# Ten products of levels and block scales moved from VectorE to GpSimd, with gathers between them

## The chip, the cores and the metric

The kernel runs on one core of a Trainium2 chip. The metric is the device time of one execution in microseconds, as the median of several runs. The profile is of one further execution.

## The reference, cut to what matters

The block takes x (2 x 1024 x 512), normalises each row, and adds to x an attention product with a block-masked weight and a gated feed-forward layer whose inputs and weights are quantised to FP4 levels and scaled back:

```python
def nvfp4_qdq(x, select_num):
    s = max(max(abs(x)) / (448 * 6), 1e-12)          # one number for the tensor
    xb = (x / s).reshape(..., D // 16, 16)
    sb = clip(max(abs(xb), axis=-1) / 6, 1e-12, 448)  # one scale for each 16 columns
    q = sign(xb / sb) * FP4_LEVELS[digitize(abs(xb / sb), FP4_BOUNDS)]
    dq = (q * sb).reshape(x.shape) * s                # level times block scale
    ...                                               # the last 128 columns are kept as they are

xn = layernorm(x)
xq = nvfp4_qdq(xn[:, up_reorder_index], 128)
wg = nvfp4_qdq(w_gate[:, up_reorder_index], 128)
wu = nvfp4_qdq(w_up[:, up_reorder_index], 128)
h = silu(xq @ wg.T) * (xq @ wu.T)
hq = nvfp4_qdq(h[:, down_reorder_index], 128)
wd = nvfp4_qdq(w_down[:, down_reorder_index], 128)
out = hq @ wd.T * mlp_output_scale + xn @ lr_A @ lr_B
result = x + xn @ (w_attn * mask).T + out
```

The product of the change is `q * sb`. The scale `s` of x needs the largest value over all of x, which needs a maximum over all partitions.

## The kernel before, in words

Each engine has its own program, written out by hand, and the engines are tied together by semaphores that a wait names and an instruction counts up. Each engine takes its instructions in order, so a wait holds everything behind it on that engine.

There are 16 tiles of 128 rows of x and 22 tiles of 128 rows of the gate and up weights, in three chunks of 8, 8 and 6 tiles. All weight tiles and x tiles are first turned on TensorE and stored, and then gathered back from memory in the order of `up_reorder_index` by indirect DMAs that GpSimd issues: `gather_w(c)` is four gathers of 512 KB for weight chunk c, `gather_x(n)` four for a quarter of x.

The stage of the change is the start loop over ten tiles, `START`: weight tiles 0 to 5, x tiles 0 and 1, weight tiles 6 and 7. It is software-pipelined over the engines. For tile i:

- ScalarE copies the gathered columns out (`rows`, line 1518), TensorE turns them (`start_turn`, line 580; x tiles line 685).
- VectorE takes the block maxima of the new tile (line 889), clips them (896), takes reciprocals (901) and scales (911). ScalarE copies the 128 kept columns (`kept`, 1529) and squares (`magic`, 958). VectorE forms the level in two steps (`shifted` 921, `level` 928) and multiplies by the block scale (`dequantised`, line 937).
- TensorE turns the tile back (`start_turn_back`, line 580). It waits for the product (`dq`), for the kept columns and for the low part of the tile before (`lo`).
- ScalarE writes the high half of the result (1523 for weights, 1539 for x), VectorE the low half (1102, 1114).

In one pass of VectorE's loop stand the maxima, clip, reciprocal and scaling of tile i+1, the two level steps and the product of tile i, and the low part of tile i-1. Beside it the loop carries the second half of x (`norm_low`, line 1003), the maxima over x (1015, 1155) and the limits of x (`x_limits`, 1092 on), which wait for the maximum over all partitions. On TensorE the loop also carries the transposes of the remaining tiles (`second_turns`) and the first eight attention tiles (`attn`, twelve matmuls each, lines 589 to 591). Behind it the loops over weight chunks and x tiles begin with `gate_up` (lines 589 to 591 from 114.75 on).

GpSimd before: gathers of all weight tiles, `gather_w(0)`, four maxima over partitions (`overall`, line 446), `gather_x(0)`, `gather_w(1)`, the maximum over x, `gather_x(1)`, and then the products of the tiles behind the first ten, which are on GpSimd already (line 491):

Of the kernel before, what the change touches and what calls it, by code (L numbers as in the profile page):

```python
# [33 lines left out]
def blocks(ap):  # L34
    return ap.rearrange("p (b j) -> p b j", j=BLOCK)
# [7 lines left out]
def spread(ap, nb):  # L43

    return ap.unsqueeze(2).broadcast_to([P, nb, BLOCK])


def ffn_kernel(nc, x, w_attn, mask, w_gate, w_up, w_down, out_scale, lr_a, lr_b, up_index, down_index, out,
# [13 lines left out]
    NBX = QX // BLOCK  # L62
# [4 lines left out]
    CJ = [2 * sum(CT[:c]) for c in range(3)]  # L67
# [10 lines left out]
    START = [("w", j) for j in range(6)] + [("x", 0), ("x", 1), ("w", 6), ("w", 7)]  # L78
    LAST = len(START) - 1
# [6 lines left out]
    with ExitStack() as ctx:  # L86
        def sb(name, shape, dt):
            return ctx.enter_context(nc.sbuf_tensor(name, shape, dt))

        def sem(name):  # L90
# [17 lines left out]
        wt = [RH[:, (NT + CJ[c]) * D:(NT + CJ[c] + 2 * CT[c]) * D].rearrange("p (k n) -> p k n", k=KT)  # L108
              for c in range(3)]
# [67 lines left out]
        uix = sb("uix", [P, KT], I32)  # L177
        dix = sb("dix", [P, FT], I32)
        qa = [sb(f"qa{p}", [P, QX], F32) for p in range(2)] + [side[:, 0:QX]]
        qz = [sb(f"qz{p}", [P, QX], BF16) for p in range(2)] + [side[:, D:D + QX // 2].bitcast(BF16)]  # L180
        qd = [sb(f"qd{p}", [P, D], F32) for p in range(2)] + [side[:, 2 * D:3 * D]]
        outb += [qd[0][:, :]]
        la += [qd[1][:, :]]
        small = [sb(f"small{p}", [P, 3, NBH if p < 2 else NBX], F32) for p in range(3)]
# [37 lines left out]
        s_wmax = sem("weight_row_max")  # L222
# [3 lines left out]
        s_wTs = [sem(f"gate_up_stored{g}") for g in range(6)]  # L226
        s_wTg = [sem(f"gate_up_turned_gathered{c}") for c in range(3)]
# [9 lines left out]
        w_rows = sem("w_rows")  # L237
# [25 lines left out]
        QW, QT, QD, QB = Quant("w"), Quant("x"), Quant("d"), Steps("h")  # L263


        gx, gw1, gos, gwg, gwu, gwd, gh = (scalar() for _ in range(7))
        ax, aw1, aos, awg, awu, awd, ah = (scalar() for _ in range(7))
# [161 lines left out]
        def _(pool):  # L429
# [14 lines left out]
            def overall(n, src, dst):  # L444
                pool.wait_ge(s_amax[n], 1)
                g.partition_all_reduce(dst, src, P, RMAX).then_inc(s_gmax[n], 1)  # L446
# [6 lines left out]
            def gather_w(c):  # L453
                for k in range(KT):
                    gather(wt[c][:, k, :], wt_dram[c], uix[:, k:k + 1], s_wTg[c])

            def gather_x(n):
                pool.wait_ge(s_xst[n], 16 * KT)
                for k in range(KT):
                    gather(x_turned[n][:, k, :], xt_dram[n], uix[:, k:k + 1], s_xg[n])  # L460
# [17 lines left out]
            overall(1, aw1, gw1)  # L478
            overall(2, aos, gos)
            gather_x(0)  # L480
            pool.wait_ge(s_wTs[2], 32)
            pool.wait_ge(s_wTs[3], 16)
            pool.wait_ge(s_wmax, 4)
            gather_w(1)
            overall(0, ax, gx)
            pool.wait_ge(w_rows, CJ[1])
            gather_x(1)

            def dequantised(Z, t, a, scales, nb, dst):
                pool.wait_ge(Z.q, t + 1)  # L490
                g.tensor_tensor(blocks(dst[:, 0:nb * BLOCK]), blocks(a[:, 0:nb * BLOCK]),
                                spread(scales[:, 1, 0:nb], nb), ALU.mult).then_inc(Z.dq, 1)

            def x_scaled_back(t, p):
                if isinstance(t, int) and t < 4:
# [382 lines left out]
        class Tile:  # L878
# [53 lines left out]
            def dequantised(self):  # L932

                self.v.wait_ge(self.Z.q, self.t + 1)
                n = self.n
                if self.k is None:
                    nc.vector.tensor_tensor(blocks(self.dq[:, 0:n]), blocks(self.a[:, 0:n]),
                                            spread(self.sm[:, 1, 0:self.nb], self.nb), ALU.mult).then_inc(self.Z.dq, 1)
                    return
                nc.vector.scalar_tensor_tensor(out=blocks(self.dq[:, 0:n]), in0=blocks(self.a[:, 0:n]), scalar=self.k,  # L940
                                               in1=spread(self.sm[:, 1, 0:self.nb], self.nb), op0=ALU.mult,
                                               op1=ALU.mult).then_inc(self.Z.dq, 1)
# [19 lines left out]
        def _(v):  # L962
# [170 lines left out]
            for i in range(LAST + 1):  # L1133
                now, new = start_tile(i), start_tile(i + 1)
                new.maxima()
                now.shifted()
                new.clip()
                now.level()
                new.inverse()
                if i >= 2:  # L1140
                    n, t = START[i - 2]
                    v.wait_ge((QW if n == "w" else QT).T, t + 1)
                now.dequantised()
                new.scaled()
                if i:
                    start_low(i - 1)
                if i < 4:
                    norm_low(8 + 2 * i)
                    norm_low(9 + 2 * i)
                if i == 1:  # L1150
                    x_max(2)
                if i == 3:
                    x_max(3)
                    v.wait_ge(s_xmx, 4)
                    V.tensor_reduce(ax, amx[:, 0:4], AX.X, ALU.max).then_inc(s_amax[0], 1)
                if i == 4:
                    x_limits()
                    v.wait_ge(s_xsc, 5)
# [623 lines left out]
```

## Time and profile before

| what | us |
|---|---|
| median of 3 runs | 550.27 |
| lowest and highest run | 547.31, 551.69 |
| profiled execution | 553.52 |
| its span, first to last instruction | 551.60 |
| TensorE busy in the span | 482.3 |
| VectorE busy | 399.5 |
| ScalarE busy | 211.1 |
| GpSimd busy | 142.1 |

Times of single instructions are from the span's start. In a timeline row the bracket at the end is the idle time of the engine just before the instruction, with what released it; "issue" is a wait for nothing that the profile shows. Engines are PE (TensorE), DVE (VectorE), ACT (ScalarE), POOL (GpSimd) and SP; POOLq is what GpSimd's sequencer itself executes.

### The profile page before, as it was taken

The page shows a single profiled execution, that of the slowest core. Times are in us where ns is not written, and L with a number is a line of the kernel's source. Part 1 is how long each engine was busy: PE and PEld are TensorE (multiplying, and loading weights), DVE is VectorE, ACT ScalarE, POOL GpSimd, SP SyncE. Part 2 cuts the span into 40 slices and gives each one's busy share as a digit, 9 for nine tenths or more (in the row PEclk, how much of TensorE's full clock was granted, in tenths as well). Part 3 has the DMA queues.
Part 4 walks back from the last instruction along what each step waited for, and adds up shares of the span by engine and source line. Part 5 has one row for each costly group of instructions (what it writes and reads, how often), then busy time and mean ns, then how long its engine had stood idle before and what let it go on. Part 6 is the DMA issues. An engine that isn't in the chain of part 4 may idle for free.

```text
span 551.6 us, 7436 instructions
## 1 busy us (share of the span) xinstructions
PE 482.3 (87%) x2574; PEld 266.2 (48%) x2574; DVE 399.5 (72%) x672; ACT 211.1 (38%) x365; POOL 142.1 (26%) x145
## 2 busy tenths in 40 slices
PE   4762488979999999999998979999985989999993
PEld 2561355535555554555444456666432434444441
DVE  2897889938888775677776588783786998999400
ACT  2744565734444443333322221322353434444300
POOL 6732600203333330000720000000124434434410
PEclk9986589979999999999999989999998899999997
DMA  8999864761111110122757000002586568977862
GB/s 260 375 406 365 270 211 153 246 227 38 38 39 38 58 57 1 64 90 78 222 105 219 11 10 1 1 1 77 116 128 91 107 108 143 139 130 122 138 115 38
DMA packets 82668, 69.45 MB, mean 126 GB/s; under 512 B 51665, under 2 KB 64977, under 8 KB 82609
## 3 DMA queue, kind: packets, MB, share of 16 engines
q1 hardware_dynamic: 72672, 40.00, 26.7%
q0 software_dynamic: 9968, 29.10, 22.1%
q8 instruction: 16, 0.26, 0.2%
q14 instruction: 12, 0.09, 0.1%
HBM read 35.33 MB, written 26.41 MB: 112 GB/s over the span
## 4 chain that ended last, share of the span: by engine, by line
PE 64%; DVE 12%; DMA 8%; issue 4%; SPq 4%; ACT 4%; POOL 2%; POOLq 0%; DVEq 0%; ACTq 0%
PE ps L589 19%; PE ps L591 18%; PE ps L590 18%; PE ps L580 8%; DMA RX<-RW 4%; SPq L356 2%; POOL RH L464 1%; SPq L422 1%; DMA RH<-in_L_ffn_w_up_dram,dix 1%; DVE amx L1015 1%; PE ps L685 1%; DMA out_dram<-qd 1%; SPq L365 1%; DMA gate_up_turned_dram<-RH 1%; DVE RW L1102 1%
## 5 line engine op out<-in xcount | busy, mean ns | idle before, releaser
L590 PE MATMUL ps<-RW,RX 128*128 128x512 f16 (+1 forms) x432 | 156.4, 362 | 0.0
L589 PE MATMUL ps<-RW,RX 128*128 128x512 f16 (+1 forms) x416 | 150.7, 362 | 2.2 <-DVE RW L1102 2.2
L591 PE MATMUL ps<-RW,RX 128*128 128x512 f16 (+1 forms) x416 | 150.1, 361 | 0.0
L589 PE MATMUL ps<-RD,RX 128*128 128x512 f16 x176 | 68.4, 389 | 12.4 <-DMA RX<-RW 9.8
L1164 DVE SCALAR_TENSOR_TENSOR RH<-ps,sc,RH 128x512 f32 (+2 forms) x48 | 32.6, 680 | 51.7 <-ACT RH L1594 51.7
L591 PE MATMUL ps<-RD,RX 128*128 128x512 f16 x176 | 68.5, 389 | 0.0
L590 PE MATMUL ps<-RD,RX 128*128 128x512 f16 x176 | 68.4, 389 | 0.0
L580 PE MATMUL ps<-ident,RH 128*128 128x128 f32 x272 | 45.9, 318 | 24.7 <-ACT RH L1518 16.1
L1594 ACT ACTIVATE RH<-ps,sc 128x512 f32<-128x512 f32 (+2 forms) x48 | 30.7, 640 | 89.4 <-PE ps L591 89.4
L590 PEld LDWEIGHTS ps<-RW,RX 128*128 128x128 f16 (+1 forms) x432 | 42.7, 99 | 39.4 <-issue 0.8
L591 PEld LDWEIGHTS ps<-RW,RX 128*128 128x128 f16 (+1 forms) x416 | 41.0, 99 | 41.4 <-issue 1.3
L589 PEld LDWEIGHTS ps<-RW,RX 128*128 128x128 f16 (+1 forms) x416 | 41.1, 99 | 39.6 <-issue 3.7
L580 PEld LDWEIGHTS ps<-ident,RH 128*128 128x128 f32 x272 | 37.3, 164 | 31.9 <-ACT RH L1518 13.2
L552 POOL TENSOR_TENSOR RW<-RW,hb 128x1248 f32<-128x1248 f32 x15 | 34.6, 2307 | 59.5 <-DVE RW L1372 52.0
L889 DVE TENSOR_REDUCE small<-ps 128x24 f32<-128x384 f32 (+1 forms) x42 | 26.7, 637 | 23.7 <-PE ps L685 21.8
L446 POOL PARTITION_ALL_REDUCE sc<-sc x7 | 2.5, 390 | 143.6 <-DVE sc L1339 106.3
L589 PEld LDWEIGHTS ps<-RD,RX 128*128 128x128 f16 x176 | 17.6, 100 | 38.8 <-issue 17.8
L1362 DVE SCALAR_TENSOR_TENSOR ps<-RH,RW 128x512 f32<-128x512 f32 (+1 forms) x48 | 30.4, 692 | 0.6
L1170 DVE TENSOR_REDUCE hb<-RH 128x32 f32<-128x512 f32 (+2 forms) x48 | 28.6, 623 | 0.3
L591 PEld LDWEIGHTS ps<-RD,RX 128*128 128x128 f16 x176 | 17.5, 100 | 21.7 <-issue 1.6
L590 PEld LDWEIGHTS ps<-RD,RX 128*128 128x128 f16 x176 | 17.6, 100 | 20.2 <-issue 1.9
L1368 DVE SCALAR_TENSOR_TENSOR ps<-RW,ps 128x1248 f32<-128x1248 bf16 (+2 forms) x18 | 23.6, 1311 | 1.4 <-ACT RW L1687 1.4
(161 smaller groups left out, 741.3 us busy)
## 6 DMA issues: line engine op xcount, KB each, us to landing
RH<-in_L_attn_data_dram SPq DMA_DIRECT2D x8, 512.0 KB, 10.0
x_turned_dram<-RX SPq DMA_DIRECT2D x16, 256.0 KB, 5.2
gate_up_turned_dram<-RH SPq DMA_DIRECT2D x3, 1024.0 KB, 11.6
out_dram<-qd POOLq DMA_DIRECT2D x12, 256.0 KB, 4.8
RD<-in_L_ffn_w_down_dram SPq DMA_DIRECT2D x1, 2752.0 KB, 10.8
w_down_turned_dram<-RH SPq DMA_DIRECT2D x10, 256.0 KB, 2.1
out_dram<-RH SPq DMA_DIRECT2D x8, 256.0 KB, 3.2
out_dram<-in_L_attn_data_dram POOLq DMA_DIRECT2D x2, 1024.0 KB, 10.5
```

Source lines behind the costliest of these rows:

```text
L356: sp.dma_start(xt_dram[g][k * P:(k + 1) * P, :].rearrange("p (t n) -> p t n", t=NT // NG), xt[:, g * NT // NG:(g + 1) * NT // NG, k, :, :] ...
L552: g.tensor_tensor(blocks(bq[t % 2][:, 0:QH]), blocks(ba[t % 2][:, 0:QH]), spread(hb[:, t, 0:NBH], NBH), ALU.mult).then_inc(QB.dq, 1)
L580: return nc.tensor.transpose(dst, src, ident[:, :])
L589: nc.tensor.matmul(dst, lh, rh, start=first, stop=False)
L590: nc.tensor.matmul(dst, lh, rl, start=False, stop=False)
L591: return nc.tensor.matmul(dst, ll, rh, start=False, stop=last)
L889: nc.vector.tensor_reduce(self.bmax, blocks(self.src), AX.X, ALU.max, apply_absolute_value=True).then_inc(self.Z.bmax, 1)
L1164: V.scalar_tensor_tensor(out=tile_of(hc[c], t), in0=ps[:, (3, 1, 1)[c] + 2 * p, 0:n], scalar=xu, in1=tile_of(hc[c], t), op0=ALU.mult, op1= ...
L1170: V.tensor_reduce(hb[:, bass.ds(t, 1), at // BLOCK:(at + n) // BLOCK].rearrange("p a b -> p (a b)"), blocks(tile_of(hc[c], t)), AX.X, ALU. ...
L1362: return V.scalar_tensor_tensor(out=blocks(pa[t % 2][:, at:at + n]), in0=blocks(part), scalar=LEVEL, in1=spread(rec[t % 3][:, b:b + n // B ...
L1368: return V.scalar_tensor_tensor(out=a, in0=bz[t % 2][:, cols], scalar=FLOOR, in1=a, op0=ALU.add, op1=ALU.add)
L1594: A.activation(tile_of(hc[c], t), ps[:, (2, 0, 0)[c] + 2 * p, 0:n], ACT.Silu, scale=xg).then_inc(h_silu, 1)
```

## The change

The product of level and block scale of the ten start tiles leaves VectorE's loop and becomes an instruction of GpSimd, in the form that the later tiles have. VectorE's wait for the turn-back of tile i-2 goes to GpSimd, and VectorE gets a wait for the product of tile i-1 ahead of the clip of tile i+1. The maximum over x stands behind the fourth product, the four gathers of the second weight chunk behind the fifth and the sixth, two each, and the gathers of the second quarter of x behind the tenth.

```diff
--- before.py
+++ after.py
@@ -478,18 +478,32 @@
             overall(1, aw1, gw1)
             overall(2, aos, gos)
             gather_x(0)
-            pool.wait_ge(s_wTs[2], 32)
-            pool.wait_ge(s_wTs[3], 16)
-            pool.wait_ge(s_wmax, 4)
-            gather_w(1)
-            overall(0, ax, gx)
-            pool.wait_ge(w_rows, CJ[1])
-            gather_x(1)
 
             def dequantised(Z, t, a, scales, nb, dst):
                 pool.wait_ge(Z.q, t + 1)
                 g.tensor_tensor(blocks(dst[:, 0:nb * BLOCK]), blocks(a[:, 0:nb * BLOCK]),
                                 spread(scales[:, 1, 0:nb], nb), ALU.mult).then_inc(Z.dq, 1)
+
+            def start_scaled_back(i):
+                if i >= 2:
+                    n, t = START[i - 2]
+                    pool.wait_ge((QW if n == "w" else QT).T, t + 1)
+                n, t = START[i]
+                dequantised(QW if n == "w" else QT, t, qa[i % 2], small[i % 2], NBX, qd[i % 2])
+
+            for i in range(LAST + 1):
+                start_scaled_back(i)
+                if i == 3:
+                    overall(0, ax, gx)
+                if i == 4:
+                    pool.wait_ge(s_wTs[2], 32)
+                    pool.wait_ge(s_wTs[3], 16)
+                    pool.wait_ge(s_wmax, 4)
+                if i in (4, 5):
+                    for k in (2 * i - 8, 2 * i - 7):
+                        gather(wt[1][:, k, :], wt_dram[1], uix[:, k:k + 1], s_wTg[1])
+            pool.wait_ge(w_rows, CJ[1])
+            gather_x(1)
 
             def x_scaled_back(t, p):
                 if isinstance(t, int) and t < 4:
@@ -1134,13 +1148,12 @@
                 now, new = start_tile(i), start_tile(i + 1)
                 new.maxima()
                 now.shifted()
+                if i:
+                    n, t = START[i - 1]
+                    v.wait_ge((QW if n == "w" else QT).dq, t + 1)
                 new.clip()
                 now.level()
                 new.inverse()
-                if i >= 2:
-                    n, t = START[i - 2]
-                    v.wait_ge((QW if n == "w" else QT).T, t + 1)
-                now.dequantised()
                 new.scaled()
                 if i:
                     start_low(i - 1)
```

## Rows read from the trace of the kernel before

**Rows 1.** Part 4 of the page, chain that ended last, shares by engine.

```profile
PE 64%; DVE 12%; DMA 8%; issue 4%; SPq 4%; ACT 4%; POOL 2%; POOLq 0%; DVEq 0%; ACTq 0%
```

**Rows 2.** Timeline of TensorE: start us, length us, line, operation, idle and releaser.

```profile
66.08 1.08 PE L580 MATMUL ps<-ident,qd 128*128 128x128 f32 x4 [0.23 <-issue]
68.44 2.79 PE L580 MATMUL ps<-ident,RH 128*128 128x128 f32 x12 [1.28 <-ACT qd L1529]
...
92.93 0.63 PE L580 MATMUL ps<-ident,qd 128*128 128x128 f32 x4 [1.48 <-DVE RW L1102]
...
114.75 0.59 PE L589 MATMUL ps<-RW,RX 128*128 128x512 f16 x1 [2.19 <-DVE RW L1102]
...
118.55 0.57 PE L589 MATMUL ps<-RW,RX 128*128 128x512 f16 x1
...
121.76 0.38 PE L591 MATMUL ps<-RW,RX 128*128 128x512 f16 x1
...
128.48 0.61 PE L685 MATMUL ps<-ident,RH 128*128 128x128 f16 x8
```

**Rows 3.** Timeline of GpSimd, the same columns.

```profile
55.19 1.36 POOL L446 PARTITION_ALL_REDUCE sc<-sc  x4 [8.49 <-issue]
...
60.73 0.95 POOL L449 DMA_INDIRECT RW<-x_turned_dram,uix  x1 [0.30 <-issue]
...
89.63 0.36 POOL L446 PARTITION_ALL_REDUCE sc<-sc  x1 [22.81 <-DVE sc L1155]
...
115.28 0.84 POOL L491 TENSOR_TENSOR qd<-qa,small 128x384 f32<-128x384 f32 x1 [8.99 <-DVE qa L928]
...
281.06 0.38 POOL L446 PARTITION_ALL_REDUCE sc<-sc  x1 [6.00 <-issue]
...
415.50 2.31 POOL L552 TENSOR_TENSOR RW<-RW,hb 128x1248 f32<-128x1248 f32 x1 [7.57 <-issue]
```

**Rows 4.** Instructions of lines 446, 491, 552: count, ns, first and last start.

```profile
L446 POOLq MODIFY_POOL_CONFIG  x4: 32/38/43, 46.7 to 275.4; - x4
...
L491 POOLq MODIFY_POOL_CONFIG  x2: 37/37/37, 106.4 to 106.4; - x2
...
L552 POOLq MODIFY_POOL_CONFIG  x2: 344/344/344, 407.7 to 407.7; - x2
```

**Rows 5.** Chain that ended last, 405 to 420: start, length, what.

```profile
410.88 4.62 issue
```

**Rows 6.** Timeline of VectorE, columns as in rows 2.

```profile
78.94 0.29 DVE L901 RECIPROCAL small<-small 128x24 f32<-128x24 f32 x1
79.15 0.53 DVE L937 TENSOR_TENSOR qd<-qa,small 128x384 f32<-128x384 f32 x1
79.60 0.55 DVE L911 SCALAR_TENSOR_TENSOR qa<-ps,small 128x384 f32<-128x384 f32 x1
...
82.91 0.56 DVE L928 SCALAR_TENSOR_TENSOR qa<-qz,qa 128x384 f32<-128x384 bf16 x1
...
89.37 0.16 DVE L1155 TENSOR_REDUCE sc<-amx 128x1 f32<-128x4 f32 x1
...
110.50 0.68 DVE L1102 SCALAR_TENSOR_TENSOR RW<-ps,RW 128x512 f16<-128x512 f32 x1
```

**Rows 7.** Stretches: busy us by engine, clock, DMA share, GB/s.

```profile
46.70:55.20 8.50, 0.00 (x0) 0.00 (x0) 6.00 (x21) 2.43 (x4) 0.01 (x1) 0.53 1.06 379
84.00:92.00 8.00, 7.45 (x45) 4.07 (x43) 7.30 (x14) 3.92 (x8) 0.36 (x1) 0.95 0.45 131
275.30:281.10 5.80, 5.80 (x32) 3.11 (x31) 2.66 (x5) 1.30 (x3) 0.04 (x1) 1.00 0.20 67
```

**Rows 8.** Timeline of ScalarE, columns as in rows 2.

```profile
106.47 0.72 ACT L1518 ACTIVATE RH<-RH,winv 128x512 f32<-128x512 f32 x1
...
109.37 0.59 ACT L1523 ACTIVATE RW<-ps 128x512 f16<-128x512 f32 x1
```

**Rows 9.** DMA issues 65.7 to 67: count, us to landing.

```profile
RH<-gate_up_turned_dram,uix POOLq DMA_INDIRECT x1, 10.1
```

## The prediction, made before the changed kernel was run

> **What bounds the kernel now.** I read the chain that ended last first: TensorE carries 64% of it and VectorE 12% [rows 1]. TensorE's timeline of the stage that the diff touches comes next [rows 2]. Up to the turn-back of tile 4 at 92.93 TensorE still waits for others: that row was held 1.48 us by VectorE's line 1102. From there it runs its own queue until the turn-backs of tiles 8 and 9, and it waits for line 1102 once more, 2.19 us, before the first large product at 114.75. From there on TensorE sets the pace, so whatever delay or gain stands at 114.75 is carried to the end. The question is therefore how far 92.93 and 114.75 move.
>
> The third view is GpSimd's timeline over the whole run [rows 3]. It has four places where GpSimd goes from one kind of work to another, and the instruction rows of three lines show what lies there [rows 4]: a pair of MODIFY_POOL_CONFIG before the first cross-partition maximum (at 46.7), before the first product of line 491 (106.4), before the maximum at 281.06 (275.3) and before the first product of line 552 (407.7). No pair stands between a gather and a maximum: between the gather of 60.73 and the maximum of 89.63 there is none. The pair belongs to the step from maximum to product or back. After three of the four the next instruction started late for no reason that the profile names: 46.7 to 55.19 is 8.5 us, 275.3 to 281.06 is 5.7 us (6.00 idle, "issue"), 407.7 to 415.50 is 7.8 us (7.57, "issue"). The last stands on the chain, 4.62 us of it after VectorE had delivered at 410.88 [rows 5]. The fourth, at 106.4, costs nothing, because its product waited until 115.28 for VectorE anyway.
>
> **The change, part by part.** Tile i of the ten has its product of levels and scales on VectorE now, 79.15 to 79.60, so 0.45 us from start to start [rows 6]. Without it the scaling of tile i+1 follows the reciprocal (78.94, 0.29 long), and starts at about 79.27 instead of 79.60: 0.33 us saved in an iteration, not 0.45.
>
> The product itself takes 0.84 us on GpSimd [rows 3] against 0.53 [rows 6], and it needs a hop to GpSimd of about 0.1 us (the maximum of 89.63 starts 0.10 after VectorE's row of 89.37 ends). It would be ready some 0.5 us later behind its level than today. That costs nothing by itself: TensorE turns tile i back only when VectorE's low part of tile i-1 is also written, and this comes after the scaling. The wait of VectorE changes: instead of the turn-back of tile i-2 it is the product of tile i-1, and it moves ahead of the clip of tile i+1. Behind it in VectorE's queue stand this clip, the level, reciprocal, scaling and low part, so a late product stops all of VectorE, then ScalarE's squares and copies and TensorE's next turn-back.
>
> The step that decides is the order on GpSimd: four products, the maximum over x, six products. Today the five early maxima stand together and the products behind them, so one reconfiguration lies under a long wait. With the change there are three on the way: maximum to product before tile 0, product to maximum behind tile 3, maximum to product before tile 4. For the step to a product the only priced row is 7.8 us; the other, 106.4 to 115.28, only says that it is below 8.9. For the step to a maximum there are two, 8.5 and 5.7 us. They differ in the DMA traffic beside them, a share of 1.06 against 0.20 [rows 7]. The new step to a maximum falls in a stretch with 0.45, nearer to 0.20, so I take 5.7. All three can lie anywhere from 5.7 to 8.5.
>
> Tile 0: the last gather of x group 0 ends at 60.73 + 0.95 = 61.68 [rows 3]. Add 7.8 for the reconfiguration, 0.84 for the product, 0.1 for the hop: TensorE turns tile 0 back at 70.4 instead of 66.08. This takes 1.08 [rows 2], and the transposes queued behind it start at 71.5 instead of 68.44. So about 3.0 us are lost, which pass through ScalarE's copies and VectorE's low part of tile 0 to everything behind.
>
> Tile 3 and the maximum: VectorE's level of tile 3, today at 82.91, moves to 82.91 + 3.0 - 0.33 = 85.6. With 0.56 for it, 0.1 and 0.84 the product of tile 3 ends at 87.1. Add 5.7: the maximum starts at 92.8. Its input would be there at 92.2 (89.37 + 0.16 + 2.7), so the reconfiguration is what ends last. It takes 0.36 and ends at 93.2.
>
> Tile 4: 93.2 + 7.8 = 101.0 for the product, 101.9 for the turn-back on TensorE, against 92.93. That is 9.0 us later. VectorE stands at the clip of tile 6 meanwhile.
>
> Behind it two smaller terms. VectorE is then ahead, but the low part of tile 8, at 110.50 [rows 6], can only come forward to the end of ScalarE's high part, 109.37 + 0.59 = 109.96 [rows 8]: 0.5 gained. And TensorE's clock: after the wait of 2.19 us before 114.75 the first ten matmuls came 0.42 us apart (114.75 to 118.55), the fourteen behind them 0.23 (to 121.76), so the restart at the lower clock cost about 1.9 us. The new wait before tile 4, from about 94 to 101.9, is longer still, so I add 1.9.
>
> The moved gathers: the four of the second weight chunk now go out between the products of tiles 4, 5 and 6, two at a time, each 1.25 us from start to start (0.95 and 0.30 of issue). Product 5 waits for two of them, 2.5 us, and product 6 for the other two; between two turn-backs TensorE has the twelve matmuls of an attention tile, 2.8 us at 0.23 each and 5.0 at the lower clock, beside its transposes, which covers it. The last is issued near 107; ScalarE wants them at 106.47 today [rows 8], so near 117. The slowest landing of such a gather was 10.1 us [rows 9], which just fits. The gathers of x group 1 move behind the product of tile 9 and are wanted at 128.48 today [rows 2], some 9 us after their place; their cover is about as long as that slowest landing. I cost both at nothing.
>
> Sum: 9.0 - 0.5 + 1.9 = 10.4 us. The profiled execution took 553.52 (span 551.60 and 1.92 around it), 3.25 over the median of the three timed runs. On its own time the sum gives 563.9, on the median 550.27 + 10.4 = 560.7.
>
> With 5.7 for each reconfiguration the same steps give 69.4 for the transposes (1.0 late), a maximum at 90.8 and tile 4 at 97.8, 4.9 late. With 8.5 they give 72.2, 96.4 and 106.2, 13.2 late. So the ends are 4.9 - 0.5 with no cost of the clock, 4.4 or 554.7, and 13.2 + 1.9 with no gain, 15.1 or 565.4.
>
> The Trainium skill, page "GPSIMD Engine Reference", section "Instruction dispatch", speaks against this change: the first call to a kernel freshly loaded on GpSimd pays about 6 us (5.95 by its measurement) that no instruction in the profile shows. The rows here agree in kind and give 5.7 to 8.5. With 5.95 at each of the three, tile 4 would be 5.6 late and the sum 7.0, or 557.3, an estimate from that page.
>
> **The rivals.** (a) Cheap reconfigurations, 5.7 each: 4.9 - 0.5 + 1.9 = 6.3, or 556.6. For it speaks the row at 275.3, against it the only priced row of the step to a product. (b) Dear ones, 8.5 each: 13.2 - 0.5 + 1.9 = 14.6, or 564.9. For it speaks the row at 46.7, against it that the stretches here carry less traffic than that one. (c) On the other side: no reconfiguration ends on the path, because it is done ahead or covered by waits, as that of 106.4 was. It decides where each is over inside the slack that is there: before tile 0 that is 68.44 - 1.08 - 0.94 - 61.68 = 4.7 us, before tile 4 92.93 - 0.94 - 89.99 = 2.0. Then VectorE's savings stand: two iterations of 0.33 ahead of 92.93 and the 0.5 behind, 1.2 us, so 549.1, and up to 1.9 less if the clock then stays up at 114.75. Against it speak the three rows.
>
> **How the numbers follow.** The forecast's sizes have 0.48, (a) 0.22, (b) 0.22, (c) 0.08. The range runs from 554.7 to 565.4, the ends of the sum, and leaves out (c) and what lies past the ends. About 1%, 5.5 us, is what a measurement of this kernel can tell from no change. The forecast, (b) and most of (a) are slower by more than that: 0.86. The rest of (a) and most of (c) lie within 1%: 0.11. Faster by over 1% would take (c) with the clock and more: 0.03.
>
> **What would show it.** In the profile of the changed kernel: three pairs of MODIFY_POOL_CONFIG among the first ten products, at about 61.7, 87 and 93; GpSimd idle behind each for 5.7 to 8.5 us with "issue" as the reason; the product of tile 0 near 69.5, the maximum near 93, the product of tile 4 near 101; VectorE idle some 8 us ahead of the clip of tile 6, with GpSimd as releaser; TensorE idle as long ahead of turn-back 4 and at half clock behind it. It is wrong if the maximum and the products follow each other without such gaps, if the gaps are there but TensorE's wait at tile 4 stays near 1.5 us, or if a delay at 114.75 is won back later.

## The result and the profile after

| what | before | after |
|---|---|---|
| median, us | 550.98 (4 runs) | 562.43 (4 runs, 557.95 to 567.66) |
| ratio of after to before | | 1.0182, 95% interval 1.0122 to 1.0241 |
| profiled execution, us | 553.52 | 559.92 |
| its span, us | 551.6 | 558.1 |

The change makes the kernel slower by 11.45 us by the medians; 10.4 was forecast, and the time of 562.43 lies inside the range of 554.7 to 565.4. The medians, here and below, are of all runs and the ratios leave out slow ones (for the most part runs over 1.5% above the fastest of their kernel), so the two need not agree: by its ratio the change costs 10.0 us (0.0182 of 550.98).

Product i and turn-back i are those of the i-th tile of `START`, counted from 0; the first large product is the first `gate_up` matmul.

The chain that ended last, shares by engine. Against [rows 1] "issue" has gone from 4% to 7%: more time in which the last chain waits for nothing that the profile shows.

```profile
PE 69%; DVE 10%; issue 7%; DMA 6%; ACT 3%; SPq 2%; POOL 1%; POOLq 0%; DVEq 0%; ACTq 0%
```

The instruction rows of the three lines of GpSimd: count, ns, first and last start. They answer to [rows 4]. Line 446 is the maximum, 484 the product of the ten tiles and of those behind, 566 the product of the last stage.

```profile
L446 POOLq MODIFY_POOL_CONFIG  x6: 11/37/37, 46.8 to 285.8; - x6
...
L484 POOLq MODIFY_POOL_CONFIG  x4: 32/57/83, 62.0 to 93.1; - x4
...
L566 POOLq MODIFY_POOL_CONFIG  x2: 344/344/344, 418.4 to 418.4; - x2
```

The rows stand for pairs. Line 484 has one at 62.0 and one at 93.1, line 446 one at 46.8, one at 285.8 and a third at 87.1, between the other two. [Rows 4] had one pair for the products, at 106.4 under a long wait, and none for the maximum over x.

GpSimd's timeline shows what lies behind each pair. The bracket is the idle time just before an instruction and what ended it; the rows answer to [rows 3].

```profile
60.93 0.94 POOL L449 DMA_INDIRECT RW<-x_turned_dram,uix  x1 [0.30 <-issue]
69.14 1.11 POOL L484 TENSOR_TENSOR qd<-qa,small 128x384 f32<-128x384 f32 x1 [7.26 <-issue]
...
86.04 0.84 POOL L484 TENSOR_TENSOR qd<-qa,small 128x384 f32<-128x384 f32 x1 [3.27 <-DVE qa L942]
92.73 0.38 POOL L446 PARTITION_ALL_REDUCE sc<-sc  x1 [5.84 <-DVE qa L942]
100.28 0.83 POOL L484 TENSOR_TENSOR qd<-qa,small 128x384 f32<-128x384 f32 x1 [7.18 <-issue]
101.30 1.19 POOL L449 DMA_INDIRECT RH<-gate_up_turned_dram,uix  x1 [0.18 <-issue]
...
103.75 0.85 POOL L484 TENSOR_TENSOR qd<-qa,small 128x384 f32<-128x384 f32 x1
```

7.26, 5.84 and 7.18 us of idle time stand before product 0, the maximum over x and product 4. The 5.84 is put down to VectorE's line 942, the level that product 3 had waited for; that level had long been used by the product at 86.04, so the name is that of an old event, and the pair at 87.1 is the cause. Between gather and product there is no such gap: the gather of 101.30 comes 0.18 after product 4, and product 5 directly behind a gather.

VectorE's timeline: the input of the maximum over x is ready at 90.72 + 0.16 = 90.88, 1.85 us before the maximum starts. Then the clip of tile 6 waits for product 4.

```profile
90.72 0.16 DVE L1168 TENSOR_REDUCE sc<-amx 128x1 f32<-128x4 f32 x1
...
101.15 0.36 DVE L910 TENSOR_SCALAR small<-small,sc 128x24 f32<-128x24 f32 x1 [5.59 <-POOL qd L484]
```

TensorE's timeline, which answers to [rows 2]: turn-back 0, the transposes behind it, turn-back 4 with its wait for GpSimd, the next transposes at the lower clock, turn-back 9 and the first large product.

```profile
70.35 1.09 PE L594 MATMUL ps<-ident,qd 128*128 128x128 f32 x4 [4.30 <-issue]
71.23 2.77 PE L594 MATMUL ps<-ident,RH 128*128 128x128 f32 x12
...
101.22 1.09 PE L594 MATMUL ps<-ident,qd 128*128 128x128 f32 x4 [9.00 <-POOL qd L484]
...
102.95 1.92 PE L594 MATMUL ps<-ident,RH 128*128 128x128 f32 x8
...
121.44 0.63 PE L594 MATMUL ps<-ident,qd 128*128 128x128 f32 x4 [1.64 <-DVE RW L1116]
...
124.76 0.59 PE L603 MATMUL ps<-RW,RX 128*128 128x512 f16 x1 [2.25 <-DVE RW L1116]
```

The first large product starts at 124.76 against 114.75, 10.0 us later. From there the kernel runs as before: VectorE's maxima of h are taken at 401.38 against 390.76, 10.6 later. The two spans differ by 6.5 us only, because the last stage of the profiled execution of before took longer: from its first product on GpSimd to the end of the span 136.1 us (415.50 to 551.60) against 130.9 (427.21 to 558.11). That part differs from execution to execution, as two executions of one kernel show below, and the timed runs are the better measure.

### The profile page after: what moved, and what is told of

Its sections match the earlier page's. It is cut to its first block, busy times and chain, and to the rows that moved or that the text cites. A ratio compares the mean times of both kernels' runs of the same rounds, so it can differ in the third digit from the quotient of the medians.

```text
span 558.1 us, 7449 instructions
## 1 busy us (share of the span) xinstructions
PE 482.5 (86%) x2574; PEld 267.6 (48%) x2574; DVE 396.5 (71%) x662; ACT 211.8 (38%) x365; POOL 149.7 (27%) x155
## 4 chain that ended last, share of the span: by engine, by line
PE 69%; DVE 10%; issue 7%; DMA 6%; ACT 3%; SPq 2%; POOL 1%; POOLq 0%; DVEq 0%; ACTq 0%
PE ps L603 20%; PE ps L604 20%; PE ps L605 20%; PE ps L594 8%; DMA RH<-in_L_attn_data_dram 5%; PE ps L699 1%; DVE amx L1029 1%; SPq L365 1%; DMA out_dram<-qd 1%; DMA RX<-RW 1%; DVE RW L1116 1%; DVE RW L991 1%; DVE RX L1017 1%; DVE wmx L1023 1%; SPq L339 1%
## 5 line engine op out<-in xcount | busy, mean ns | idle before, releaser
L594 PE MATMUL ps<-ident,RH 128*128 128x128 f32 x272 | 46.8, 323 | 24.9 <-ACT RH L1531 15.4
L594 PEld LDWEIGHTS ps<-ident,RH 128*128 128x128 f32 x272 | 38.8, 169 | 31.7 <-ACT RH L1531 12.6
L484 POOL TENSOR_TENSOR qd<-qa,small 128x384 f32<-128x384 f32 x24 | 20.5, 853 | 77.3 <-DVE qa L942 61.1
L446 POOL PARTITION_ALL_REDUCE sc<-sc x7 | 2.5, 393 | 126.9 <-DVE sc L1352 106.4
L594 PE MATMUL ps<-ident,qd 128*128 128x128 f32 x120 | 19.3, 286 | 16.7 <-POOL qd L484 9.0
L603 PEld LDWEIGHTS ps<-RD,RX 128*128 128x128 f16 x176 | 17.5, 100 | 33.1 <-issue 10.9
L605 PEld LDWEIGHTS ps<-RD,RX 128*128 128x128 f16 x176 | 17.6, 100 | 21.9 <-issue 1.9
## 6 DMA issues: line engine op xcount, KB each, us to landing
gate_up_turned_dram<-RH SPq DMA_DIRECT2D x3, 1024.0 KB, 13.3
```

The lines of the kernel that those rows point to most:

```text
L594: return nc.tensor.transpose(dst, src, ident[:, :])
L603: nc.tensor.matmul(dst, lh, rh, start=first, stop=False)
L605: return nc.tensor.matmul(dst, ll, rh, start=False, stop=last)
```

## The experiments

The theory: GpSimd is reconfigured at every step from a maximum over partitions to a product or back, each time 5.7 to 8.5 us from its preceding instruction on, and the change puts three of these on the path. The first rival is that a product on GpSimd, with its hop and its new wait of VectorE, is itself the cost, the second that the moved gathers are. The experiments ran in three groups, each on one chip with runs of the kernel before beside it: the first four below (before 552.06 us), those that take more maxima away (551.34), and those that move the gathers of the second chunk, with a repeat (552.49). All ratios are to these.

**The maximum over x taken away from GpSimd.** The products stay there. The maximum goes through TensorE (a transpose of the column of 128 partial maxima), VectorE (a reduction of the row) and TensorE again (a product with a row of ones), and the limits of x are taken one pass later.

```diff
             for i in range(LAST + 1):
                 start_scaled_back(i)
-                if i == 3:
-                    overall(0, ax, gx)
...
+        def to_row(n, bank, at, src):
+            nc.tensor.wait_ge(s_amax[n], 1)
+            turn(ps[0:1, bank, at:at + P], src).then_inc(s_gmax[n], 1)
+
+        def to_all(n, bank, at):
+            nc.tensor.wait_ge(s_amax[n], 2)
+            nc.tensor.matmul(ps[:, bank, at:at + 1], ident[0:1, 0:1].broadcast_to([1, P]), tops[n][0:1, :],
+                             start=True, stop=True).then_inc(s_gmax[n], 1)
```

> The changed kernel, with the maximum over x taken through TensorE and VectorE (a transpose of the column of 128 partial maxima, a reduction of the row, a product with a row of ones) instead of GpSimd, so that no maximum stands between the products; the limits of x are computed one pass later. The ten products and the moved gathers stay as changed. Theory (the reconfigurations of GpSimd are the cost): only one pair of MODIFY_POOL_CONFIG before the products is left, the product of tile 4 follows its level within 1 us, the first large product of TensorE starts at about 116.6 instead of 124.8 (114.75 before, 3.0 for tile 0, less 1.2 for VectorE's shorter passes), and the time is about 2 us over the kernel before, 0.3%. Rival (the products are late because GpSimd takes 0.84 us and a hop for what VectorE did in 0.53, or because the gathers stand between them): the time stays near that of the changed kernel, 10 us over before.

Measured: median 555.96, ratio 1.0053 (1.0017 to 1.0089), which is 2.9 us over the kernel before, where about 2 were expected and the rival had 10. On GpSimd's timeline only the gap before product 0 is left; product 4 follows its level.

```profile
69.24 0.83 POOL L485 TENSOR_TENSOR qd<-qa,small 128x384 f32<-128x384 f32 x1 [7.75 <-issue]
...
92.37 0.84 POOL L485 TENSOR_TENSOR qd<-qa,small 128x384 f32<-128x384 f32 x1 [5.66 <-DVE qa L954]
```

Turn-back 4 starts at 93.77 instead of 101.22, and the first large product at 117.08 (116.6 expected) instead of 124.76. So 7.7 of the 10.0 us went with the two reconfigurations around one maximum.

**The gathers of the first quarter of x moved behind product 1, in addition.** Then the remaining reconfiguration begins right behind the four early maxima and lies beside the wait for the first level.

```diff
-            gather_x(0)
...
             for i in range(LAST + 1):
                 start_scaled_back(i)
+                if i == 1:
+                    gather_x(0)
```

> As the kernel with the maximum on TensorE, and the four gathers of the first quarter of x moved behind the second product, so that the one reconfiguration starts at about 57 and is over before the level of tile 0 at 65. Theory: turn-back 0 is back at about 66.5, the first large product at about 113.6 and the time 1 to 2 us under the kernel before. Rival (the first reconfiguration costs nothing, as tile 0 has slack): no difference to the kernel with the maximum on TensorE alone.

Measured: 553.1, ratio 0.9988 (0.9939 to 1.0036), no difference to the kernel before that the runs can tell. The pair stands at 57.1 now, and product 0 at 66.02 waits for its level, which ends at 65.93, and no longer with "issue":

```profile
66.02 0.84 POOL L484 TENSOR_TENSOR qd<-qa,small 128x384 f32<-128x384 f32 x1 [8.87 <-DVE qa L955]
```

The first large product starts at 115.07, in an execution whose transposes ahead of turn-back 0 had already started 0.57 us later than before (63.62 against 63.05). All that the change lost is back, but nothing beyond it: the 1 to 2 us under the kernel before and the first large product at 113.6 that were expected did not come. Against the first experiment the first large product is 2.0 earlier, against its rival of no difference, but the intervals of the runs overlap. Why the shorter passes bring nothing in these two executions shows in TensorE's granted clock (columns: stretch, its length, busy time by engine, then the clock, where 1.00 is 2.4 GHz and 0.50 is 1.2, the DMA share, which is the mean busy share of the DMA engines as the profile counts it, and GB/s). The first stretch begins at turn-back 2, the second at turn-back 4; the first fence is of the kernel before, the second of this one.

```profile
80.90:84.30 3.40, 3.40 (x17) 3.09 (x18) 3.40 (x9) 1.30 (x3) 0.00 (x0) 0.57 0.06 17
92.93:95.20 2.27, 2.27 (x23) 2.01 (x24) 2.20 (x11) 1.27 (x3) 0.00 (x0) 1.00 0.82 312
```

```profile
81.15:83.20 2.05, 2.05 (x18) 1.92 (x19) 2.05 (x6) 1.07 (x3) 0.00 (x0) 1.00 0.48 144
91.77:95.80 4.03, 4.03 (x24) 3.34 (x25) 3.24 (x14) 1.59 (x3) 2.79 (x4) 0.63 0.91 258
```

Before, the granted clock was at 0.57 behind turn-back 2, ahead of which TensorE had waited 2.11 us, and at full speed behind turn-back 4. Here it stays at full speed behind turn-back 2 (1.78 us of waiting ahead of it) and is at 0.63 behind turn-back 4 (1.64 us ahead of it). From turn-back 2 to 3 it takes 4.36 us (81.15 to 85.51) where it took 6.03 (80.90 to 86.93): 1.67 gained. From turn-back 4 to 5 it takes 6.45 (91.77 to 98.22) where it took 4.38 (92.93 to 97.31): 2.07 lost, 0.42 of it for the small products of the maximum (the kernel without maxima, below, has them too and takes 4.80 at a granted clock of 1.00).

**A spare maximum put back.** The kernel of the last experiment with one maximum over partitions between products 3 and 4, whose result nobody uses. It takes 0.38 us on GpSimd.

```diff
                 if i == 1:
                     gather_x(0)
+                if i == 3:
+                    pool.wait_ge(s_amax[0], 1)
+                    g.partition_all_reduce(gx, ax, P, RMAX).then_inc(s_pool, 1)
```

> As the kernel with the gathers behind product 1, and a maximum over partitions on GpSimd put back between products 3 and 4; its result is used by nobody. Theory: the two reconfigurations around it come back, the product of tile 4 waits for the second of them and ends near 98, so TensorE's turn-back 4 comes some 6 us later and restarts at the lower clock; the time rises by 6 to 9 us over the same kernel without the spare maximum. Rival (what cost time was the wait of VectorE for the maximum's result, not the reconfiguration): no change, since nobody waits for this result.

Measured: 561.15, ratio 1.0153 (1.0101 to 1.0206). GpSimd's timeline has both gaps again, and TensorE's has the wait (the last row, of line 597).

```profile
89.50 0.38 POOL L500 PARTITION_ALL_REDUCE sc<-sc  x1 [5.99 <-DVE qa L958]
97.05 0.83 POOL L484 TENSOR_TENSOR qd<-qa,small 128x384 f32<-128x384 f32 x1 [7.18 <-issue]
...
97.98 1.09 PE L597 MATMUL ps<-ident,qd 128*128 128x128 f32 x4 [9.04 <-POOL qd L484]
```

The first large product moves from 115.07 to 122.26. An instruction of 0.38 us whose result is not used costs 8.05 us by the medians and 9.1 by the ratios; 6 to 9 were expected. Its input was there at 87.51, two us before it started, so it did not wait for VectorE. That is the two reconfigurations around it by themselves, and it settles the first rival: the products, the hop and VectorE's new wait are the same in the two kernels.

**The longer path of the maximum alone.** The kernel before, products on VectorE, with only the maximum over x through TensorE (the same functions as in the first diff).

> The kernel before, its ten products on VectorE, with the maximum over x through TensorE as above. A control for the path through TensorE alone: theory and rivals expect the time of the kernel before within 0.3%, 549 to 552, and the first large product within 0.5 us of 114.75.

Measured: 552.26, ratio 0.9991 (0.9958 to 1.0024); first large product at 114.38. The replacement costs nothing that can be measured, so the 7.7 us of the first experiment are not bought with it.

**The moved gathers put back.** The changed kernel with the second chunk's gathers again ahead of product 0; the maximum over x stays where the change puts it.

```diff
             gather_x(0)
+            pool.wait_ge(s_wTs[2], 32)
+            pool.wait_ge(s_wTs[3], 16)
+            pool.wait_ge(s_wmax, 4)
+            gather_w(1)
...
                 if i == 3:
                     overall(0, ax, gx)
-                if i == 4:
-                    ...
-                if i in (4, 5):
-                    for k in (2 * i - 8, 2 * i - 7):
-                        gather(wt[1][:, k, :], wt_dram[1], uix[:, k:k + 1], s_wTg[1])
```

> As the changed kernel, with one part undone: the four gathers of the second weight chunk stand again right behind the gathers of the first quarter of x, ahead of product 0. Theory, in which the gathers between the products cost nothing and the work in front of product 0 is on the path: the pair of MODIFY_POOL_CONFIG moves from 62.0 to about 67, product 0 from 69.1 to 74, turn-back 0 from 70.35 to about 75, and all behind it, turn-back 4 included, by 4.5 to 5 us; the three late starts stay. The median some 5 us over the changed kernel, ratio to the kernel before 1.025 to 1.030. Rival, that the gathers between products 4, 5 and 6 cost something there: product 5 and 6 come earlier behind turn-back 4 and part of the 5 us is won back by the first large product, ratio 1.015 to 1.022.

Measured: 571.15, ratio 1.0341 (1.0283 to 1.0399), over the 1.025 to 1.030 of the theory, whose upper end the interval still holds, and far from the rival's 1.015 to 1.022. The first large product starts at 130.94, 6.2 later than with the change, where 4.5 to 5 were expected. Most of the difference is the length of the first reconfiguration: its pair stands at 66.7, and product 0 starts at 75.10.

```profile
75.10 0.83 POOL L488 TENSOR_TENSOR qd<-qa,small 128x384 f32<-128x384 f32 x1 [8.49 <-issue]
```

That is 8.4 us from the pair on, against 7.1 in the changed kernel (62.0 to 69.14). The stretches of the changed kernel (first fence) and of this one (second fence), from pair to product 0 and to product 4, differ in the second column from the end, the DMA share, at the first product and hardly at the other:

```profile
62.00:69.10 7.10, 2.79 (x12) 2.42 (x12) 6.19 (x11) 4.78 (x10) 0.00 (x0) 0.50 0.60 212
...
93.10:100.20 7.10, 0.00 (x0) 0.00 (x0) 2.36 (x11) 1.26 (x3) 0.00 (x1) 0.69 0.43 159
```

```profile
66.70:75.10 8.40, 0.00 (x0) 0.00 (x0) 1.72 (x3) 1.85 (x4) 0.00 (x0) 0.50 0.74 286
...
98.90:106.10 7.20, 0.00 (x0) 0.00 (x0) 2.25 (x10) 1.27 (x3) 0.01 (x1) 0.73 0.41 152
```

The second rival falls too: moved back, the gathers win nothing between the products and cost 6.2 us ahead of product 0, where there is no slack. By the ratios the two kernels are 8.8 us apart, on different chips; the 2.6 us beyond these 6.2 were not traced to a cause.

**Every later maximum off GpSimd.** The kernel of the second experiment, with the maxima over w_down and h through TensorE as well. GpSimd then changes its kind of work once.

```diff
-            overall(5, awd, gwd)
...
-            overall(6, ah, gh)
...
+            to_row(5, 4, 0, awd)
...
+                if t == EARLY:
+                    to_row(6, 4, 256, ah)
+                    to_all(6, 4, 256 + P)
```

> As the run with the gathers behind product 1 (the maximum over x on TensorE, ten products on GpSimd), and in addition the maxima over w_down and over h go through TensorE (a transpose, a reduction on VectorE, a product with a row of ones), so that GpSimd changes its kind of work once, from the four early maxima to product 0, and never again. Theory that each change costs 5.7 to 8.6 us from the preceding GpSimd instruction on, and the time where it stands on the path: one pair of MODIFY_POOL_CONFIG in the whole trace after the first, near 57; none near 276 and 409; the first product of the last stage starts within 1.5 us after VectorE's maxima of h instead of some 8 us behind the pair, so 4.6 us of issue leave the chain and about 1 us for the two steps on TensorE comes in: 3 to 4 us less than with the gathers behind product 1 alone, about 549, ratio 0.992 to 0.995. Rival, that the last stage is paced by something else (its products 7.2 us apart): the first product earlier by as much, but the end of the span unchanged, ratio 0.998.

Measured: 541.28, ratio 0.9843 (0.9790 to 0.9896), some 8 us less than the second experiment where 3 to 4 were expected. The only pair behind the one at 46.4 stands at 56.0. The first product of the last stage waits for VectorE's line 1410, which ends at 410.89:

```profile
410.98 2.31 POOL L564 TENSOR_TENSOR RW<-RW,hb 128x1248 f32<-128x1248 f32 x1 [3.02 <-DVE RW L1410]
```

In [rows 3] it started at 415.50 after 7.57 of "issue", so this row is 4.5 earlier; from VectorE's maxima of h to this product it is 21.1 us (389.89 to 410.98) against 24.7 before (390.76 to 415.50), 3.6 gained. TensorE's wait for the first transposed rows of h is 3.31 us (before 422.80) instead of 6.60 (before 427.77). These 3.6 us are as expected. Not so the place of the product: it was to start within 1.5 us of the maxima of h and starts 21.1 behind them, as VectorE's work in between comes first. The rest of the 8 us is in the timed runs and not in the profiled execution, which at 549.26 was 8 us slower than the median; its cause stays open (see the last experiment).

**No maximum on GpSimd at all, with the ten products there or on VectorE.** The four early maxima go through TensorE and VectorE too, so that no pair is left behind the one at 1.28, which every trace has near its start, before an instruction that follows 0.1 us later; the gathers of x stand ahead of product 0 again. The second kernel has the same maxima, but the ten products on VectorE as in the kernel before.

```diff
-            overall(3, awg, gwg)
-            overall(4, awu, gwu)
-            overall(1, aw1, gw1)
-            overall(2, aos, gos)
...
+            to_row(3, 7, 0, awg)
+            to_row(4, 7, P, awu)
+            two_to_all(3)
+            to_row(1, 7, 2 * P, aw1)
+            to_row(2, 7, 3 * P, aos)
+            two_to_all(1)
```

> The ten products on GpSimd, and none of the seven maxima: the four early ones also go through TensorE and VectorE. Theory of the changes of kind: no late start of 5 us or more after any pair of MODIFY_POOL_CONFIG on the path, since GpSimd then executes products and gathers only; product 0 follows its level by about 0.1 us, turn-back 0 lies near 64 instead of 66.1 in the kernel before, the first large product near 112.5 and the first product of the last stage 1 to 1.5 us behind the maxima of h. Together about 5 us under the kernel before, near 547, ratio 0.988 to 0.993. Rival, that a product on GpSimd is held for several us for another reason than the maxima: the gaps with issue stay in front of product 0 or 4, ratio 1.00 or more.

> All seven maxima through TensorE and VectorE as in the kernel without maxima on GpSimd, but the ten products stay on VectorE as in the kernel before. This separates what the moved products bring from what the missing changes of kind bring. Theory: the products on GpSimd, once nothing holds them, are worth little, since each pass of VectorE is 0.33 us shorter at most two times ahead of turn-back 4 and the clock of TensorE gives some of it back; so within 1 us of the kernel without maxima, near 547 to 548, ratio 0.989 to 0.995. Rival, that the products on GpSimd bring the 0.33 us in every pass: 3 us more than the other, ratio 0.995 to 1.00.

Measured: with the products on GpSimd 540.82, ratio 0.9825 (0.9774 to 0.9877); on VectorE 544.97, ratio 0.9897 (0.9859 to 0.9935). Both beat the kernel before and the changed one; the first is faster than the 0.988 to 0.993 that were expected, the second within its 0.989 to 0.995. Products 0 and 4 now follow their levels, which end at 64.46 and 88.01:

```profile
64.54 0.84 POOL L483 TENSOR_TENSOR qd<-qa,small 128x384 f32<-128x384 f32 x1 [5.81 <-DVE qa L968]
...
88.15 0.84 POOL L483 TENSOR_TENSOR qd<-qa,small 128x384 f32<-128x384 f32 x1 [5.66 <-DVE qa L968]
```

Turn-back 0 stands at 65.48, 0.6 earlier than in [rows 2] and not the 2 that were expected. Of the 9.6 us that the first kernel gains by its ratio, 6.5 stand in its trace at the first product of the last stage (408.96 against 415.50); the rest was not traced to a cause. The two kernels differ by 4.15 us in the medians, with intervals that overlap, and by 1.83 at the first large product (111.17 and 113.00): against the "within 1 us" of the theory and the 3 us of the rival, which the runs do not decide between. TensorE's timeline from turn-back 2 to turn-back 3 shows where they part most, first with the products on GpSimd, then on VectorE.

```profile
78.93 0.63 PE L589 MATMUL ps<-ident,qd 128*128 128x128 f32 x4 [1.28 <-DVE RW L1156]
79.39 1.47 PE L589 MATMUL ps<-ident,RH 128*128 128x128 f32 x12
...
83.30 0.60 PE L589 MATMUL ps<-ident,qd 128*128 128x128 f32 x4
```

```profile
79.39 0.63 PE L576 MATMUL ps<-ident,qd 128*128 128x128 f32 x4 [2.11 <-DVE RW L1143]
79.86 2.24 PE L576 MATMUL ps<-ident,RH 128*128 128x128 f32 x12
...
85.43 0.60 PE L576 MATMUL ps<-ident,qd 128*128 128x128 f32 x4
```

With the shorter pass TensorE waits 1.28 instead of 2.11 us for turn-back 2, and the granted clock behind it is 1.00 (78.93 to 81.00) instead of 0.67 (79.39 to 82.30); from turn-back 2 to 3 it takes 4.37 instead of 6.04, 1.67 less. The kernels of the next experiment have the products on GpSimd too and take 4.37 and 4.36. The 1.83 in all are 0.46 at turn-back 2, these 1.67, 0.76 lost again in TensorE's wait at turn-back 4 (1.63 instead of 0.86), and 0.46 gained behind turn-back 8. So in the traces the products on GpSimd are worth a little under 2 us here, once no reconfiguration stands before them, most of it by the clock; that the timed runs tell the two kernels apart is not shown.

**The gathers' place without reconfigurations, and the best kernel once more.** The best kernel is the one without maxima on GpSimd and with the products there. It ran again, beside a version with the second chunk's gathers ahead of product 0 (the diff of the gathers above, made on it).

> As the kernel without maxima on GpSimd and with the ten products there, with the second chunk's four gathers right behind those of the first quarter of x. Theory: product 0, which there starts at 64.5 as its level is done, waits for the last gather, until about 65.7 to 66.7, so turn-back 0 lies 1 to 2 us later, and the wait of TensorE behind it absorbs part of it; turn-back 4 and the first large product 0.5 to 1.5 us later, the ratio 0.001 to 0.003 higher than without the move. Rival, that the gathers between products hold products 5 and 6 up on the path: the first large product earlier than 111.2 and the ratio lower.

> The kernel without maxima on GpSimd once more, beside its version with the gathers first on the same chip. Theory: ratio within 0.977 to 0.988 again. In the first look the profiled execution took 8 us longer than the median of the timed ones, and in its last stage the large products stood waiting for the transposing transfers several times (2.1 us at 440 among them). If that is where executions of one kernel differ, an execution of about 541 us shows the same starts up to the first product of the last stage, near 409, and the products there 7.2 us apart throughout. Rival: the executions differ before 409.

Measured: gathers first 542.70, ratio 0.9823 (0.9768 to 0.9879); the best kernel 542.94, ratio 0.9824 (0.9768 to 0.9880). The move of the gathers makes no difference by the runs. In the traces, counted from the first gather of x, the first large product is 57.9 us behind it with the gathers first (54.51 to 112.42) and 57.1 without (56.01 to 113.15): 0.8 us, within what was expected, and below what the runs tell. Turn-back 0 is only 0.4 us later by the same count (11.86 against 11.47), where 1 to 2 were expected.

Two traces of the best kernel, of executions of 549.28 and 542.84 us, also show where executions differ. TensorE's waits of over 2 us for transposing transfers in the last stage, two in the first trace and one in the second:

```profile
420.92 0.58 PE L607 MATMUL ps<-RD,RX 128*128 128x512 f16 x1 [3.66 <-DMA RX<-RW]
440.31 0.56 PE L607 MATMUL ps<-RD,RX 128*128 128x512 f16 x1 [2.13 <-DMA RX<-RW]
```

```profile
423.31 0.38 PE L607 MATMUL ps<-RD,RX 128*128 128x512 f16 x1 [3.27 <-DMA RX<-RW]
```

The first took 138.5 us from the first product of the last stage to the end of the span (408.96 to 547.47), the second 129.8 (411.23 to 541.03), with the same instructions: 8.7 us. In the second, GpSimd's products there are 7.17 to 7.18 us apart from the third on, as expected; in the first up to 9.88. The second began that stage 2.3 us later, so the rival is right in part, since executions also differ ahead of 409 (the first gather of x at 54.02 and 56.01). Over the twelve traces of this case the same stretch took 129.7 to 130.9 us in three (the changed kernel, the first experiment, this second trace) and 133.9 to 138.5 in nine, and kernels with and without later maxima are in both groups. What makes the transfers late in one execution and not in another was not tried, nor whether the kernels without later maxima meet it less often, which would explain the rest of their gain.

## Why the prediction was right, and where its sizes were off

**The three reconfigurations.** Forecast at 61.7, 87 and 93, found at 62.0, 87.1 and 93.1. This was the deciding step, and the spare maximum shows it as a cause and not only as a gap in a timeline. The Trainium skill, page "GPSIMD Engine Reference", section "Instruction dispatch", gives about 6 us (5.95) for the first call to a freshly loaded kernel. The three here took 7.1, 5.6 and 7.2 from pair to instruction, and the measurement decides: with that page's figure the sum was 7.0 us, an estimate that leaves 3.0 of the 10.0 at the first large product unexplained.

**Their length.** I took 7.8 to a product and 5.7 to a maximum. To a maximum it was 5.6 (87.1 to 92.73). To a product it was 7.1 and 7.2, 0.6 to 0.7 less than the one row that I had, 407.7 to 415.50 of [rows 4] and [rows 3]. With eight gathers ahead of the pair instead of four it took 8.4.

**Tile 0 to tile 4.** Product 0 at 69.14 (69.5 forecast), turn-back 0 at 70.35 (70.4), the transposes at 71.23 (71.5), end of product 3 at 86.88 (87.1), maximum at 92.73 (92.8), product 4 at 100.28 (101.0), turn-back 4 at 101.22 (101.9). So the term of 9.0 measured 8.3. The input of the maximum was there at 90.88 and not at 92.2: I had moved it by the whole delay of tile 0, but in the changed kernel the clock stays up behind turn-back 2 (1.47 us for the twelve transposes at 83.80, against 2.75 at 81.36 before), and turn-back 3 came at 87.69, only 0.8 later than the 86.93 of before. My working let the 3.0 us of tile 0 pass to everything behind and had no term for that. That the miss cost nothing was luck: the reconfiguration was what ended last, by 1.85 us, where I had it last by only 0.6. VectorE's wait at the clip of tile 6 was 5.59 and not some 8, as it had work of its own until 95.56.

**The smaller terms.** From turn-back 4 to 8 the changed kernel takes 17.98 us (101.22 to 119.20) against 15.65 before (92.93 to 108.58): 2.3 for the clock, where 1.9 was taken. From turn-back 8 to 9 it gains 0.5 (2.24 against 2.75), the 0.5 of the sum, and from there to the first large product 0.1. Together 8.3 + 2.3 - 0.5 - 0.1 = 10.0, against 10.4; that it came so near is in part luck, as 0.7 too much at tile 4 and 0.4 too little for the clock offset each other.

**The gathers** were costed at nothing on the path; the kernels with them put back show that this holds, and that ahead of product 0 they would have cost 6.2.

**What I left out** is what the forecast does not cover behind 114.75: the reconfiguration in the last stage took longer in this execution, 418.4 to 427.21, 8.8 us against 7.8, and the last stage differs by several us from one execution to the next. The ratio gives the 10.0 us of the trace (6.7 to 13.3 on 550.98), the medians 11.45; the interval covers both.

**Rival (c)** had all reconfigurations covered and gave 549.1, 1.2 us under before. The second experiment builds nearly that case: 0.9988, or 0.7 us under, with an interval of 3.4 below to 2.0 above. Its mechanism was incomplete: the shorter passes brought 1.67 us through the clock at one turn-back, and a fall of the clock at another took that back.

## What to carry to other kernels

Before an instruction is moved to GpSimd, list in order what that engine executes, mark every step between a maximum over partitions and elementwise work, and charge each with the idle time that the trace shows behind its pair of MODIFY_POOL_CONFIG, from the end of the preceding instruction on; an instruction of 0.38 us cost 8 us here. If the other kind of work can leave the engine altogether, do that first: the product that made this kernel 1.8% slower became part of one that is 1.8% faster, of which 1.0 comes with the maxima alone (0.9897, and the two intervals overlap). If it cannot, order the work so that the reconfiguration lies under a wait, as the second experiment did. On "reduce along partition dim" the Trainium skill, page "GPSIMD Engine Reference", section "Engine selection", names GpSimd as the engine to use. With seven small maxima among products the runs here show the other choice ahead, 0.9825 with TensorE and VectorE.

## What the runs showed of the hardware that was not expected

The time from a pair to its instruction was not one number. To every maximum behind a pair, but for a kernel's first, it was 5.6 to 6.1 us, at DMA shares of 0.18 to 0.56; to the first it was 8.3 to 9.6 at 1.06 to 1.07. To a product of the start loop, where nothing else ended last, it was 7.1 to 7.7 at 0.40 to 0.60 and 8.4 at 0.74. To the first one of the last stage it was 7.6 to 8.2 at 0.38 to 0.47 and 8.8 at 0.39, so the share alone does not set it; that the traffic lengthens it at all is not shown, as no run changed it alone.

TensorE's clock can make a wait worth more than its length: with 0.8 us less of waiting ahead of turn-back 2, TensorE took 1.67 us less from there to turn-back 3, as the granted clock was 0.67 behind the wait of 2.11 us and 1.00 behind that of 1.28. But it was 0.63 behind a wait of 1.64 us at turn-back 4 in the second experiment and 1.00 behind one of 1.78 at its turn-back 2, so the length of the last wait alone does not tell which it will be.
